# Padding ahead of two SBUF buffers, so that both operands of the expert products start at other offsets

## What was changed

Two unused tensors are allocated: 64 float32 (256 bytes in each partition) ahead of `v_m`, and 80 float32 (320 bytes) ahead of `work`. No instruction is added or taken away.

```diff
         g.band = sb("band", [P, 2 * P])
         g.edge = sb("edge", [P, P])
+        sb("apart_values", [P, 64])
         g.v_m = sb("v_m", [P, 2, 2, TB, P], F32R)
         g.k_st = sb("k_st", [P, 2, GP, N], F32R)
+        sb("apart_work", [P, 80])
         g.work = sb("work", [P, 4 * (6 * P + P)], F32R)
         g.split = sb("split", [P, 2, DC, N], F32R)
```

## The computation

```python
xn = layernorm(x)
# attention
q, k, v = heads(xn @ Wqkv + bqkv)
scores = where(abs(i - j) <= 64, q @ k.T * 16 ** -0.5, float32_min)
attn = softmax(scores) @ v @ Wout + bout
# experts
logits = xn @ router_w + router_b
gating = softmax(where(top2(logits), logits, -1e30))
h = relu(xn @ w1[e] + b1[e])            # layer 1
y = h @ w2[e] + b2[e]                   # layer 2
out = x + attn + sum_e gating[e] * y[e]
```

## Baseline

| | before |
|---|---|
| median of 3 runs | 959.34 us |
| profiled execution, its time | 958.15 us |
| its span in the trace | 956.4 us |
| granted TensorE clock, mean | 0.995 |
| TensorE matmul busy (7684 instructions) | 918.7 us (96%) |
| TensorE weight load busy | 892.8 us (93%) |
| VectorE busy | 816.5 us (85%) |
| ScalarE busy | 738.7 us (77%) |
| GpSimd busy | 498.6 us (52%) |
| chain that ended last | TensorE 77%, VectorE 11%, ScalarE 5% |

### Its profile

The page is one execution under the profiler, slowest core; times in us unless marked ns, Lnnn a source line. Parts: engine busy times, 40 slices in busy tenths (PEclk is TensorE's granted clock), DMA queues, the critical chain, the costliest instruction groups (busy, mean ns, idle before and its releaser), DMA issues.

```text
span 956.4 us, 27577 instructions
## 1 busy us (share of the span) xinstructions
PE 918.7 (96%) x7684; PEld 892.8 (93%) x7684; DVE 816.5 (85%) x2173; ACT 738.7 (77%) x1983; POOL 498.6 (52%) x700
## 2 busy tenths in 40 slices
PE   5998899999999999999999999999999999999996
PEld 4887888899999999999899999999999999999996
DVE  6886899998888888888788888888888888888885
ACT  4555899899999999999967777666677777777773
POOL 5211023155555555555546666666666666666662
PEclk9999899999999999999999999999999999999999
DMA  4989423444454444444263222221222222222210
GB/s 143 357 302 328 124 67 116 117 128 137 136 136 137 136 136 136 135 140 133 61 198 50 35 39 41 38 43 28 35 38 40 44 44 44 35 40 41 34 17 1
DMA packets 69885, 95.34 MB, mean 100 GB/s; under 512 B 15566, under 2 KB 48977, under 8 KB 69713
## 3 DMA queue, kind: packets, MB, share of 16 engines
q1 hardware_dynamic: 52816, 77.97, 26.6%
q0 software_dynamic: 17024, 16.88, 11.1%
HBM read 62.91 MB, written 35.53 MB: 103 GB/s over the span
## 4 chain that ended last, share of the span: by engine, by line
PE 77%; DVE 11%; issue 5%; ACT 5%; POOL 1%; DMA 0%; DVEq 0%; SPq 0%; ACTq 0%; POOLq 0%
PE ps_experts L1597 23%; PE ps_experts L1581 23%; PE ps_attend L1201 9%; PE ps_attend L1185 6%; PE ps_project L508 4%; DVE weights_qkv L875 4%; DVE work L886 3%; PE ps_attend L1171 3%; ACT weights_qkv L1091 2%; PE ps_project L486 2%; PE ps_attend L1233 2%; ACT work L1104 1%; PE ps_experts L1568 1%; PE ps_project L475 1%; PE ps_attend L1210 1%
## 5 line engine op out<-in xcount | busy, mean ns | idle before, releaser
L1091 ACT ACTIVATE weights_qkv<-weights_qkv,low 128x256 f32<-128x256 f32 (+1 forms) x512 | 240.2, 480 | 1.0 <-DVE low L875 1.0
L1523 ACT ACTIVATE hid<-ps_experts,b_s 128x256 f32<-128x256 f32 x312 | 130.9, 473 | 136.8 <-PE ps_experts L1581 136.2
L1581 PE MATMUL ps_experts<-work,q_st 128*128 128x256 f32 x1872 | 231.1, 283 | 0.1
L1581 PEld LDWEIGHTS ps_experts<-work,q_st 128*128 128x128 f32 x1872 | 227.4, 192 | 0.3 <-issue 0.3
L1419 POOL DMA_INDIRECT out<-y,target x78 | 129.5, 1661 | 126.3 <-DVE y L1490 109.8
L886 DVE TENSOR_TENSOR work<-ps_attend,work 128x512 fp32r<-128x512 f32 (+1 forms) x256 | 158.3, 619 | 39.1 <-ACT work L1104 38.6
L1201 PE MATMUL ps_attend<-work,v_m 128*80 128x256 f32 (+7 forms) x1536 | 186.9, 271 | 2.1 <-DVE inv_t L899 1.6
L1597 PE MATMUL ps_experts<-v_m,work 128*128 128x256 f32 x624 | 179.4, 287 | 0.7 <-DVE split L1465 0.7
L1597 PE MATMUL ps_experts<-k_st,work 128*128 128x256 f32 x624 | 176.5, 283 | 0.0
L1597 PE MATMUL ps_experts<-v_m,split 128*128 128x256 f32 x624 | 176.5, 283 | 0.0
L1201 PEld LDWEIGHTS ps_attend<-work,v_m 128*80 128x80 f32 (+3 forms) x1536 | 170.3, 162 | 3.8 <-issue 3.8
(11 more groups left out here) (181 smaller groups left out, 1703.2 us busy)
## 6 DMA issues: line engine op xcount, KB each, us to landing
weights_qkv<-in_w SPq DMA_DIRECT2D x15, 1024.0 KB, 6.1
qk_hi<-weights_qkv SPq DMA_DIRECT2D x16, 512.0 KB, 5.1
qk_lo<-weights_qkv SPq DMA_DIRECT2D x16, 512.0 KB, 6.0
q_st<-qk_hi SPq DMA_DIRECT2D x128, 64.0 KB
k_st<-qk_hi SPq DMA_DIRECT2D x128, 64.0 KB
xn_rows<-weights_qkv SPq DMA_DIRECT2D x8, 512.0 KB, 5.1
k_st<-qk_lo SPq DMA_DIRECT2D x64, 64.0 KB
q_st<-qk_lo SPq DMA_DIRECT2D x64, 64.0 KB
```

The costliest lines, as they stand in the source:

```text
L1091: ins = act.activation(wt[:, ring, at_tile(i)], wt[:, ring, at_tile(i)], ACT.Exp, bias=low[:, ring, i:i + 1], scale=-1.0, accum_out=total[ ...
L1523: ins = act.activation(hid[:, n % 2, j], ps[:, bank_h[n], j * ROWS:(j + 1) * ROWS], ACT.Relu, bias=b1[:, ds(e * FC + 2 * n + j, 1)])
L1581: ins = pe.matmul(ps[:, bank_h[m // 2], m % 2 * ROWS:(m % 2 + 1) * ROWS], w[:, c, m * P:(m + 1) * P], xx[:, c, :], start=(k == 0), stop=(k ...
```

## A guess before measuring

The prediction took TensorE alone to bound the expert stage, with nothing added or removed and 13 ns a matmul that no address moves. The likeliest sum was zero, giving 958 us, between 936 and 963 us.

## Measured

Run time went down by 2.2%.

The changed kernel takes 937.38 us (median of 4 runs, 936.87 to 938.25) against 958.80 us for the kernel before, run beside it: a ratio of 0.978, 95% interval 0.9763 to 0.9797. The span of the profiled execution went from 956.4 to 935.2 us with the same instructions and the same mean granted clock, 0.995.

A forecast was written before the change was run, and what follows sets the result against it.

The forecast's parts named there:

- likeliest case: Whole kernel: the gains and losses most likely sum to zero, giving 958 us; within 0.3% had a chance of 0.52.
- What bounds the stage: Expert stage, from about 482 us to the end: TensorE alone bounds it, idle 0.1 us ahead of layer 1's 1872 products.
- The excess over streaming: Expert matmuls: 256 columns stream in 0.107 us, so some 13 ns a matmul are not streaming, at most 49 us.
- Neither a step of 256 nor one of 64 shows: Expert layers at 256 and 0 agree within 1 ns; projection halves 64 bytes apart both take 0.70 us.
- A cost of changing weights that no address moves: Expert matmuls: the 13 ns beyond streaming come from changing weights, so the padding gives nothing back.
- The rival named, 935 us: Experts: 0 and 256 equally bad, 320 removes half the 13 ns, 959 - 24 = 935 us; faster by over 0.3%: 0.32.
- Faster by over 0.3%: Whole kernel: the outcome of a time more than 0.3% below the kernel before, given a chance of 0.32.
- The range: Whole kernel: the time was expected between 936 and 963 us.
- Attention as neutral: Attention: scores swap distances 0 and 256 between heads, weighted values get 320; likeliest sum zero.

## Afterwards

### Why the prediction was right in its range and wrong in its likeliest case

The main cause: the distance between two matmuls of 256 columns with 128 columns of weights, from start to start, depends on how far apart the two operands start, modulo 256 bytes. With 0 or 256 bytes between them it is 120.0 ns. In the changed kernel, with 320 in layer 1 and the reverse in layer 2, it is 113.4 ns in 35 of the 39 blocks of each layer, and 117.8 in the others. The expert stage is 3744 such matmuls one behind another. Added up over its blocks, the starts in the two traces lie 21.2 us closer, which is what the span lost. What shows that it is the difference: with all operands of the expert products starting at 64 the kernel took 959.55 us, with the padding ahead of `work` alone, which puts 64 bytes between the operands of layer 1, 937.65 us, and with the padding ahead of `v_m` alone, which takes layer 1 from a difference of 256 to 0, 958.70 us.

- **What bounds the stage: right.** The prediction had TensorE alone there, with no other engine in the chain. Idle ahead of the layer 1 products was 0.1 us before and after.
- **The excess over streaming: right.** Of each 120 ns, 13 were more than 256 columns take at 2.4 GHz, the level of the granted clock (1.00 over the expert stage before and after), which put a bound of 49 us on the gain. 6.2 ns a matmul in layer 1 and 5.4 in layer 2 came back, 21.2 us.
- **"Neither a step of 256 nor one of 64 shows": this step failed.** It had two legs. The first was that layer 1 at a difference of 256 and layer 2 at 0 keep the same distance. That is true, 120.0 ns in both (the 121 that the prediction read for layer 2 holds the slower matmuls behind the transposes), and it says nothing of 320: the pattern repeats after 256 bytes, so 0 and 256 are one point. With layer 1 moved from 256 to 0 its block of 48 took 5.76 us as before. The second took the two halves of a projection product, the high part of the weights 64 bytes further in one than in the other and 0.70 us each, for a sign that 64 does nothing. Those products stream 512 columns. With TensorE running alone, 48 of them took 11.09 us at a difference of 256 and 11.17 us at 320, in their steady part 226.7 and 228.9 ns each: nearly the same and the other way round, where 256-column products fell from 120 to 117.9 ns or less. (The projection's own step is from 0 to 192 modulo 256 by the sizes in the code, which was not timed with 512 columns.) Nor can three matmuls read to 0.01 us show 2 ns each, and one of the three takes the low part of the weights, which has no such step.
- **"A cost of changing weights that no address moves": wrong,** as it followed from that step. It put the gain at nothing, and it was 21.2 us: about half of the 13 ns moves with the address.
- **The rival named, 935 us: right in its mechanism, and lucky in its size.** It supposed that 0 and 256 are equally bad and that 320 takes half of the 13 ns away. Measured: 937.38 us. No row stood behind the half. Had all blocks stayed at the 117.8 ns that TensorE alone kept at 320, an estimate is 958.8 - 3744 x 0.0022 = 951 us. "Faster by over 0.3%" had a chance of 0.32.
- **The range: luck.** 936 to 963 us holds the result by 1.4 us, and its lower end came from no sum; the 935 us of the rival lay outside it. The forecast of 958 us missed by 21.
- **Attention as neutral: nearly.** Its weighted values, with 80 columns of weights for most heads, lost 0.6 us. That is the 448 matmuls with 80 columns of weights and 256 moving, whose mean distance went from 116.9 to 118.4 ns, 0.7 us in all. With TensorE alone the same shape went from 113.3 ns at a difference of 0 or 256 to 117.3 at 64 or 320.

The Trainium skill, page "TensorE: Matmul & The Clock Gate", section "Back-to-back issue gap", has N / 2.4 + 2.5 ns for the gap of a matmul by itself, and says that in a stream of weight loads and matmuls both set the spacing. An estimate from the formula is 109.2 ns for 256 columns. The blocks of this stream, with a weight load for every matmul, kept 113.4 ns at best and 120.0 at worst, so here the measurement decides. The same page, section "Step-by-step: what each phase is for", says that the two operands come through independent read ports. A distance that changes with nothing but their relative start (120.0 ns at a difference of 0, 117.8 at 64, with TensorE alone) shows that they are not without effect on each other in these products.
The Trainium skill, page "SBUF — State Buffer", section "SBUF: two separate sides", says that TensorE never waits on another engine for its port. The run with TensorE alone agrees: the 120.0 ns was there with the other engines idle.

What stays open: that the weight load of the next matmul meets the stream of the current one is the nearest reading, but it is not shown, as no run took the weight loads away. Nor is it settled what picks 113.4 or 117.8 ns when a block starts. Only one trace was kept of each kernel, so whether the same blocks are the slow ones in every execution is open too.

### What to carry to other kernels

Where TensorE has no idle time and its matmuls still stand further apart than their columns need, compare the starts of the two operands modulo 256 bytes before taking the excess for fixed. Here 256 bytes of padding did nothing, and a difference of 64 modulo 256 was worth 2.2%, or 1.2% in a third placement of the buffers with the same differences. Judge it from products of the same two widths, since with 80 columns of weights and 256 moving, or with 512 columns moving, the effect ran the other way. And read several steps, as one block may keep another steady distance than the next.

### What the runs showed of the hardware that was not expected

- Two steady distances with the same code and addresses. In the changed kernel the first four layer 1 blocks kept 117.8 ns and the other 35 kept 113.4. With `work` and `split` back at their old starts and the expert weights' buffers moved to 64 bytes before them modulo 256, the differences modulo 256 are the same, but the two distances took turns with a period of six steps, and the kernel took 946.51 us in place of 937.4.
- How a block is entered can decide: with TensorE alone and a difference of 192, a block of 48 matmuls took 5.62 us behind another block of 256 columns (at a difference of 0 or 320) and 5.87 us behind four matmuls of 128 columns.
- The steady 120.0 ns at 0 and 256 showed no such second level: all 39 blocks of layer 1 kept it in the kernel before and with all operands of the expert products starting at 64.
- Starts 32, 96, 128 and 160 bytes apart gave 117.9, 119.6, 118.8 and 118.5 ns over 48 distances with TensorE alone: 96 was as slow as 0 in its steady part (120.1 ns), and none reached 113.4.
